# Pausing the last layer's result gathers after every batch, and grouping GpSimd's inverse roots behind them

### Which function is being tuned?

```python
def _L3_ffn_ref(x, shared_w1, shared_w2, experts_w1, experts_w2, gate_w):
    x_flat = x.reshape(T, D)                       # T = 2048, D = 256, HIDDEN = 1024
    shared = jnp.einsum('td,dh->th', x_flat, shared_w1.T)
    shared = jnp.einsum('th,hd->td', jax.nn.silu(shared), shared_w2.T)
    gate_logits = x_flat @ gate_w.T
    top_k_gates, top_k_idx = jax.lax.top_k(gate_logits, TOP_K)      # TOP_K = 2
    top_k_gates = jax.nn.softmax(top_k_gates, axis=1)
    gates = gates.at[jnp.arange(T)[:, None], top_k_idx].set(top_k_gates)
    h = jnp.einsum('td,ehd->teh', x_flat, experts_w1)
    expert_out = jnp.einsum('teh,edh->ted', jax.nn.silu(h), experts_w2)
    selected = jnp.einsum('ted,te->td', expert_out, gates)
    return (shared + selected).reshape(B, S, D)
x = _layernorm(x + _L3_ffn_ref(x, ...), axis=-1)
```

### Which lines change?

GpSimd waits, behind the four gathers of every batch but the last, until they have landed (each gather adds 16 to its batch's semaphore, so four add 64). The inverse roots of batches 0 and 1 stand behind the gathers of batch 3 and those of 2 and 3 behind the gathers of batch 5, where that of batch 0 stood behind the gathers of batch 4 and that of 1 behind those of batch 5. Those of 4 to 7 stay behind all gathers; those of 2 and 3 are no longer among them.

```diff
                     nc.gpsimd.indirect_dma_start(m_.yg[2 * t + k], None, slots_y,
                                                  bass.IndirectOffsetOnAxis(ap=m_.slots[:, k * NT + t:k * NT + t + 1], axis=0))\
                         .then_inc(g.gathered[t // 2].sem, 16)
-                if t in (9, 11):
-                    power(t // 2 - 4)
-            for b in range(2, B):
+                if t % 2 == 1 and t + 1 < NT:
+
+                    pool.wait_ge(g.gathered[t // 2].sem, g.gathered[t // 2].base + 64)
+                if t in (7, 11):
+                    power((t - 7) // 2)
+                    power((t - 7) // 2 + 1)
+            for b in range(4, B):
                 power(b)
```

### Where does the old version spend its time?

One profiled execution on the slowest core, in us unless ns is written; L12 is line 12 of the kernel. 1 busy time (PEld: TensorE's weight loads), 2 busy tenths in 40 slices (PEclk: granted clock), 3 DMA queues, 4 the chain that ended last, 5 costly groups with the idle time before them and its releaser, 6 DMA issues.

```text
span 3299.0 us, 60200 instructions
## 1 busy us (share of the span) xinstructions
PE 3073.9 (93%) x23977; PEld 2605.3 (79%) x23977; DVE 1873.5 (57%) x3900; ACT 1727.0 (52%) x3748; POOL 1534.5 (47%) x1167
## 2 busy tenths in 40 slices
PE   7998999999898898998998989899998999999995
PEld 5776888888675566897666878788886888799995
DVE  4765222222566466787554765676775666665554
ACT  4764333323375554565665653466665666645553
POOL 1223444344212675685235651333334554559984
PEclk8999999999899999999998999999999999999997
DMA  2002000000000010442001011010001000046652
GB/s 67 3 12 82 20 20 24 38 1 1 21 3 24 1 52 1 148 180 78 3 6 43 9 53 40 1 54 1 1 1 37 6 6 1 27 151 224 223 165 76
DMA packets 49860, 156.99 MB, mean 48 GB/s; under 512 B 9370, under 2 KB 29502, under 8 KB 37168
## 3 DMA queue, kind: packets, MB, share of 16 engines
q1 hardware_dynamic: 45840, 142.91, 12.7%
q0 software_dynamic: 3744, 10.23, 1.1%
HBM read 142.07 MB, written 10.26 MB: 46 GB/s over the span
## 4 chain that ended last, share of the span: by engine, by line
PE 81%; DVE 10%; ACT 4%; POOL 2%; issue 1%; another core or an unknown queue 1%; DMA 0%; SPq 0%; DVEq 0%; ACTq 0%; POOLq 0%
PE banks L2712 11%; PE bank L1214 6%; PE bank L2730 5%; PE bank L3571 5%; PE banks L3543 5%; PE bank L1200 4%; PE bank L1231 4%; PE banks L1279 4%; PE bank L1267 4%; PE bank L1251 3%; PE bank L3116 3%; PE banks L3098 3%; PE bank L1956 3%; PE bank L2093 2%; PE bank L1970 2%; DVE nmax L2436 2%
## 5 line engine op out<-in xcount | busy, mean ns | idle before, releaser
L1413 POOL TENSOR_TENSOR prob<-prob,inv 128x512 f32<-128x512 f32 x320 | 331.7, 1042 | 398.8 <-DVE inv L1465 389.4
L1300 ACT ACTIVATE prob<-banks,nmax 128x256 f32<-128x256 f32 x640 | 297.3, 474 | 156.1 <-DVE nmax L1459 156.1
L2847 POOL TENSOR_TENSOR hL<-product,hH 128x512 fp32r<-128x512 f32 x128 | 166.0, 1297 | 316.1 <-ACT hH L2791 316.1
L2898 DVE TENSOR_TENSOR product<-banks,silu 128x512 f32<-128x512 f32 x128 | 88.6, 692 | 380.8 <-PE banks L2712 324.7
L2436 DVE TENSOR_REDUCE nmax<-banks 128x4 f32<-128x1024 f32 (+1 forms) x192 | 217.6, 1134 | 150.0 <-PE banks L1992 81.7
L2783 ACT ACTIVATE silu<-banks 128x512 f32<-128x512 f32 x128 | 76.5, 598 | 362.4 <-PE banks L2712 362.4
L1459 DVE TENSOR_REDUCE nmax<-banks 128x2 f32<-128x512 f32 x320 | 215.5, 686 | 20.9 <-PE banks L1279 16.5
L2712 PE MATMUL banks<-xH,upH 128*128 128x512 f32 x512 | 201.1, 393 | 1.2 <-DVE xL L2890 1.2
L2712 PE MATMUL banks<-xL,upH 128*128 128x512 f32 x512 | 200.8, 392 | 0.0
L2712 PE MATMUL banks<-xH,upL 128*128 128x512 f32 x512 | 199.2, 389 | 0.0
L3601 ACT ACTIVATE banks<-banks 128x512 f32<-128x512 f32 x124 | 72.3, 584 | 203.5 <-PE banks L3543 176.6
(11 more groups left out here) (630 smaller groups left out, 11005.9 us busy)
## 6 DMA issues: line engine op xcount, KB each, us to landing
W<-in_L_ffn_experts SPq DMA_DIRECT2D x80, 1024.0 KB, 5.5
W<-in_L_ffn_experts SPq DMA_DIRECT2D x8, 1536.0 KB, 8.0
slots_y<-W SPq DMA_DIRECT2D x23, 256.0 KB, 6.2
W<-strips SPq DMA_DIRECT2D x4, 768.0 KB, 7.0
W<-in_L_ffn_experts SPq DMA_DIRECT2D x9, 256.0 KB, 4.1
W<-in_L_ffn_experts SPq DMA_DIRECT2D x1, 2048.0 KB, 7.4
rows_x<-X SPq DMA_DIRECT2D x1, 2048.0 KB, 7.8
out<-X SPq DMA_DIRECT2D x8, 256.0 KB
```

The source lines that it names most:

```text
L1300: ins = nc.scalar.activation(m_.prob[p % 2][:, e * 512 + j * S:e * 512 + (j + 1) * S], bank(key)[:, j * S:(j + 1) * S], ACT.Exp, bias=m_.n ...
L1413: nc.gpsimd.tensor_tensor(pr, pr, m_.inv[:, slot(p, e):slot(p, e) + 2].unsqueeze(2).to_broadcast([P, 2, S]), ALU.mult)\
L2847: nc.gpsimd.tensor_tensor(m_.hL[:, at], m_.product[s % 2][:, :], m_.hH[:, at].bitcast(F32), ALU.subtract).then_inc(g.h_low.sem, 1)
```

### How long did it take before?

| | us |
|---|---|
| median of 3 runs (lowest to highest) | 3271.23 (3268.77 to 3278.68) |
| the profiled execution: span | 3299.0 |
| TensorE busy over the span | 3073.9 |
| GpSimd busy over the span | 1534.5 |
| first of the 32 gathers starts, in the profiled execution | 3214.34 |

### What did the forecast say?

It took TensorE to set the pace until the first gather, then gathers stalling the other engines. Of about 18 us recovered, late landing left 15 us: 3271.2 - 15 = 3256 us, range 3245 to 3270.

### Did it help?

The kernel needs nearly the same time, 0.31% more.

| | median us | runs | ratio to the kernel before, 95% interval |
|---|---|---|---|
| before | 3274.47 | 4 (3268.77 to 3278.68) | |
| after | 3285.00 | 4 (3282.61 to 3290.66) | 1.0031 (1.0017 to 1.0045) |

The change makes the kernel about 10 us, 0.3%, slower. Yet its traced execution (span 3280.9 us) is 18 us shorter than the traced one of before (3299.0 us). A span is 1.7 to 1.8 us shorter than the time of its own execution wherever both are on record, so the traced execution of before took some 3301 us, and not 3299.0. The two traces don't show the difference that was measured, and the first question is which of them is unlike the timed executions.

The account below looks back on a forecast made before the run.

Parts of the forecast that it names:

- most of the 13.5 us stall and some of the later one, together about 18 us, should go: While twenty gathers issue, ScalarE idles 13.47 us; later gathers cost a few more; pauses every 5 us recover about 18 us.
- Unbroken gathering holds up instruction fetches: During twenty gathers on end, 3214.34 to 3238.17 us, other engines dry up because their instruction fetches are held up.
- the twelve later gathers: Gathers after the first twenty, running to 3267.6 us, said to cost a few microseconds by held-up fetches too.
- Eight batches of issue and landing, 59 us to the last landing: Paused gathers of eight batches take 8 x 7.4 = 59 us, so the last rows land near 3273.5 us.
- a start at 3270 us: Last batch's work could have begun at 3288.3 - 18 = 3270 us, if its rows had landed by then.
- A landing of 2 to 3 us: Wait behind each batch's four gathers until rows land, estimated at 2 to 3 us from a 256 KB store's 3.1 us.
- ScalarE may wait some 3 us for the roots; that has slack.: Inverse roots of batches 0 and 1 come behind batch 3's landing; ScalarE may wait some 3 us, with slack in the unit.
- The strongest way to a slower kernel: Pauses too short for fetches, stall stays, roots behind batch 3 hold sixteen gathers; end 3279 us; slower by over 0.3%: 0.07.

### Why was the prediction wrong?

The forecast was 3256 us, 15 us faster; measured were 3285.0 against 3274.5 us, 10.5 us slower.

The main cause of the measured outcome: the pauses make the gathers end late. Each of the seven holds GpSimd for 2 to 4 us, 17.4 us in all, and the last gather is issued 59.4 us after the first where a second trace of the kernel before has 40.7 us. In that trace there are only 5.7 us of slack between the last landing and the last batch's first sum on VectorE, so some 13 us come through to the end of the traced execution, and 10.5 us in the medians. The roots of batches 4 to 7 stand behind the last gather as well, so ScalarE's last four batches start late by the same cause. With the pauses alone the kernel took 3283.7 us (ratio 1.0029), with the new places of the roots alone 3273.4 us (0.9996), with three pauses instead of seven 3276.2 us (1.0008).

- "most of the 13.5 us stall and some of the later one, together about 18 us, should go." The prediction took a standstill of TensorE, VectorE and ScalarE beside the gathers as the cost that the pauses would remove. This is the step that failed. The standstill was real in the trace that was read, but it belonged to that execution and not to the kernel. A second trace of the same kernel shows TensorE busy through the whole stream of gathers, with a span of 3273.7 us, and 25 timed runs take at most 3282.8 us. There was nothing for the pauses to give back. The hint lay in the two times of the kernel before: the traced span was 28 us above the median of the runs, where a span is otherwise 1.7 to 1.8 us below its own execution's time, and the second trace's span lies within 3 us of the median. The prediction subtracted a gain found in a 3299 us execution from a 3271 us median.
- Unbroken gathering holds up instruction fetches, and the twelve later gathers cost a few microseconds in the same way. As a rule this fell too: a second trace of the kernel before and one with only the roots moved have the same stream of gathers and no standstill. The fetches are not shown as the cause even in the first trace. No instruction packet moved in its 23 us from 3220 us on, but all three engines had gone on 1.0 to 2.9 us before the next one came at 3245.5 us, and that one came at the same point of TensorE's matmuls as in the second trace, to within 1 us. What held the engines up in the one execution stays open.
- Eight batches of issue and landing, 59 us to the last landing. That term came out 3 us too small: the last batch's sum, which waits for that landing, starts 62.1 us after the first gather. It was set against a start at 3270 us, 56 us after the first gather, taken from the stalled trace; in a usual execution that sum starts 49.3 us after it. So the cost of the pauses was named and sized nearly right, and offset against a gain that did not exist.
- A landing of 2 to 3 us, estimated from a store. A gather takes 2.7 to 2.9 us at the median in the trace after, and the pauses for it take from 1.95 to 4.0 us. The Trainium skill ("DMA: Bandwidth & Descriptors", "Anatomy of one DMA — SWDGE (gpsimd) path") gives a DMA issued by GpSimd a fixed 2.0 us plus its bytes over 436e3; for 128 KB that works out to an estimate of 2.3 us. The trace's 2.7 to 2.9 us is a little above it. The same page advises ("Rules for kernel authors") to issue a DMA early and wait for it late, as the fixed part then overlaps: the pauses do the reverse, behind every batch but the last, and 17.4 us of GpSimd's time is what this case shows for it.
- "ScalarE may wait some 3 us for the roots; that has slack." The wait for the roots of batches 0 and 1 was 6.1 us, larger than said, and TensorE lost 2 us by it. That it does not set the end was right, as TensorE was done 30 us before it. With the pauses alone ScalarE's wait before the last unit grew to 17 us and TensorE's hold-up to 13 us, and the kernel took no longer, though only about 1 us was left there. The later waits for roots, 8.42 us for batch 2 and 10.25 us for batch 4, were not in the prediction; the last one lies on the chain that ended last.
- The strongest way to a slower kernel was given as a standstill that stays, with roots that hold back the gathers until batch 1 is complete. In the trace after, the root of batch 0 waited 4.0 us for the landing of the rows and not for a variance. The slower outcome came by the plain sum of the landings, which the prediction had in its own forecast.

### What carries over to other kernels?

Before a stall in a trace is counted as a gain, compare the traced execution's span with the timed runs. Here it was 28 us above their median, and the second trace's within 3 us of it; where the two lie so far apart, the stall may be missing from the runs that are timed, and a second trace can show it. A wait for the landing put between asynchronous gathers turns a latency that overlapped, 2 to 4 us each time, into time of the issuing engine; weigh the sum against the slack between the last landing and its first use, which here was 5.7 us in one trace. Packets that are missing from an instruction queue during a standstill are no sign of its cause by themselves: look whether the engines went on before or behind the next packet. And a wait that shows on another engine can be worth nothing: with the roots moved and no pauses, ScalarE's waits for them fell from 6.2 to 2.4 us, and the time stayed at a ratio of 0.9996.

### What did the runs show of the hardware?

In one of three traced executions without pauses, TensorE, VectorE and ScalarE stood still for 9.9, 20.2 and 13.5 us while GpSimd's gathers went on at 1.25 us each and a DMA share of 0.35, with no packet on the instruction queues from 3220 to 3243 us. It ended some 3 us after GpSimd had stopped issuing. The other two had the same stream of gathers and no standstill. The next instruction packet came at 3245.5 us, when the three engines had been going again for 1.0 to 2.9 us, so the packets don't show missing instructions as the cause. What the cause was stays open.
